# Stage 3 of a fused two-layer kernel: the third norm's products in the next tile, the weight pieces in other groups, the token scale later, the last stage's first loads earlier

## The edit

The third norm's products move from group 36 of the next tile to group 0 of the one after it (for the last two tiles: group 38 of tile 4, and after it). The pieces get other groups. The norm's mean, variance and subtractions come one group later, the token scale's steps one to five groups later, and the quantizing products at group 23 and not 19. The last tile's mean goes behind the last stage's first group. The last stage's first loads (`cw`, `cb`, the tokens of its first tile) are issued in stage 3, for which its buffers change places; the rounded tokens pass in float32 between GpSimd and VectorE.

```diff
@@ slots()
-                        n = int((j >= 11 and j % 3 < 2, j % 4 < 3)[t]) if t < 2 else int(
-                            j in (7, 8, 9, 10, 18, 26, 27, 28, 29, 30, 31))
+                        n = int((j >= 9, j >= 4 and j % 3 < 2)[t] if t < 2 else 9 <= j < 23)
                     else:
-                        n = 2 if j >= 34 else 0
+                        n = (2 if 34 <= j < 39 else 0) if t < 2 else 2 if 34 <= j < 38 else 0
@@ p3_sync
+            e.wait_ge(S["dqp"], 6 * DCH)
+            e.dma_start(cw[:], io["cw"].rearrange("p c t -> p (c t)")).then_inc(S["p4cw"], 16)
+            e.dma_start(cb4[:], io["cb"]).then_inc(S["p4cw"], 16)
...
+                    if t == NT - 1 and j == 33:
+                        p4_load(e, 0)
@@ p3_gpsimd
-                    if t and j == 36:
+                    if t >= 2 and j == 0:
+                        gpsimd_n3(e, t - 2)
+                        gpsimd_x_spill(e, t - 2)
+                    if t == NT - 1 and j == 38:
                         gpsimd_n3(e, t - 1)
                         gpsimd_x_spill(e, t - 1)
-                    if t >= 2 and j == 19:
+                    if t >= 2 and j == 23:
                         gpsimd_x_mult(e, t - 2)
@@ gpsimd_x_integer
-            e.tensor_scalar(Xq(ch, t), Xc(ch, t * ST, (t + 1) * ST), MAGIC, MAGIC, ALU.add,
-                            ALU.subtract).then_inc(S["x3mg"], 1)
+            xs = Xc(ch, t * ST, (t + 1) * ST)
+            e.tensor_scalar(xs, xs, MAGIC, MAGIC, ALU.add, ALU.subtract).then_inc(S["x3mg"], 1)
@@ vector_x_round
-            e.tensor_tensor(Xq(ch, t), Xq(ch, t), r1b[:], ALU.mult).then_inc(S["x3ts"], 1)
+            e.tensor_tensor(Xq(ch, t), Xc(ch, t * ST, (t + 1) * ST), r1b[:], ALU.mult).then_inc(S["x3ts"], 1)
@@ p3_tensor
-                    if t and j == 1:
+                    if t and j == 2:
                         tensor_ln_mean(e, LNE["3", t - 1])
-                    if t and j == 9:
+                    if t and j == 10:
                         tensor_ln_var(e, LNE["3", t - 1])
...
-                    if t >= 2 and j == 14:
+                    if t >= 2 and j == 18:
                         tensor_x_max(e, t - 2, LNE["3", t - 1])
-                    if t >= 2 and j in (16, 18):
-                        tensor_x_rows(e, t - 2, (j - 16) // 2)
-            tensor_ln_mean(e, LNE["3", NT - 1])
+                    if t >= 2 and j in (21, 23):
+                        tensor_x_rows(e, t - 2, (j - 21) // 2)
@@ tensor_tail
-            if i == 1:
+            if i == 0:
+                tensor_ln_mean(e, LNE["3", NT - 1])
+            if i == 3:
                 tensor_ln_var(e, LNE["3", NT - 1])
-            if i in (4, 10):
-                tensor_x_max(e, 3 + (i - 4) // 6, LNE["3", NT - 1])
...
+            if i in (8, 14):
+                tensor_x_max(e, 3 + (i - 8) // 6, LNE["3", NT - 1])
@@ p3_scalar and scalar_tail
-                        if j == 2:
+                        if j == 3:
                             scalar_ln_msq(e, ev)
...
-                    if t >= 2 and j in (17, 19):
-                        scalar_x_rows(e, t - 2, (j - 17) // 2)
+                    if t >= 2 and j in (22, 24):
+                        scalar_x_rows(e, t - 2, (j - 22) // 2)
@@ p3_vector
-                    if t and 3 <= j < 11:
-                        vector_ln_sub(e, LNE["3", t - 1], j - 3)
+                    if t and 4 <= j < 12:
+                        vector_ln_sub(e, LNE["3", t - 1], j - 4)
...
-                    if t >= 2 and j == 12:
+                    if t >= 2 and j == 13:
                         vector_x_max(e, t - 2)
-                    if t >= 2 and j == 15:
+                    if t >= 2 and j == 18:
                         vector_x_scale(e, t - 2)
@@ vector_tail
-            for t, a in ((3, 11), (4, 18)):
+            for t, a in ((3, 15), (4, 23)):
@@ p4_sync and p4_load
-            e.wait_ge(S["p3gd"], 32 * NT)
...
-            p4_load(e, 0)
...
-                e.wait_ge(S["p3mm"], 40 * NT)
+                e.wait_ge(S["p3mm"], 40 * NT if t else 40 * NT - 8)
```

More of the change, by code:

```diff
@@ L282, in build_fused @@
             sb(s4, "p4pad0", [128, 360], F32)
-            xq = [sb(s4, f"p4xq{i}", [128, DCH * TW], BF16) for i in range(2)]
-            cw = sb(s4, "cw4", [128, 96], F32)
+            acc = sb(s4, "p4acc", [128, DCH * TW // 2], F32)
+            xq1 = sb(s4, "p4xq1", [128, DCH * TW], BF16)
             cwm = sb(s4, "cwm4", [128, 96], F32)
-            cb4 = sb(s4, "cb4", [128, 32], F32)
             cmx = sb(s4, "p4cmx", [128, 16], F32)
             csum = sb(s4, "p4csum", [128, 8], F32)
-            sb(s4, "p4pad1", [128, 1536], F32)
+            sb(s4, "p4pad1", [128, 1664], F32)
             w1q = sb(s4, "p4w1q", [128, DCH * DH], F8)
-            sb(s4, "p4pad2", [128, 200], F32)
+            cw = sb(s4, "cw4", [128, 96], F32)
+            cb4 = sb(s4, "cb4", [128, 32], F32)
+            sb(s4, "p4pad2", [128, 72], F32)
             w2q = sb(s4, "p4w2q", [128, 32 * 1024], F8)
@@ L303, in build_fused @@
             rs4 = sb(s4, "p4rs", [128, OW], F32)
-            sb(s4, "p4pad3", [128, 56], F32)
-            acc = sb(s4, "p4acc", [128, 4 * OW], F32)
+            sb(s4, "p4pad3", [128, 40], F32)
+            xq = [sb(s4, "p4xq0", [128, DCH * TW], BF16), xq1]
             ps_mu4 = ps(s4, "p4mu", [128, 512])
@@ L1601, in p3_tensor @@
                         tensor_wmean(e)
-                    if t >= 2 and j == 14:
+                    if t >= 2 and j == 18:
                         tensor_x_max(e, t - 2, LNE["3", t - 1])
-                    if t >= 2 and j in (16, 18):
-                        tensor_x_rows(e, t - 2, (j - 16) // 2)
-            tensor_ln_mean(e, LNE["3", NT - 1])
+                    if t >= 2 and j in (21, 23):
+                        tensor_x_rows(e, t - 2, (j - 21) // 2)
         def tensor_tail(e, i):
-            if i == 1:
+            if i == 0:
+                tensor_ln_mean(e, LNE["3", NT - 1])
+            if i == 3:
                 tensor_ln_var(e, LNE["3", NT - 1])
-            if i in (4, 10):
-                tensor_x_max(e, 3 + (i - 4) // 6, LNE["3", NT - 1])
[L1613 to L1616, removed]
+            if i in (8, 14):
+                tensor_x_max(e, 3 + (i - 8) // 6, LNE["3", NT - 1])
+            if i in (9, 15):
+                tensor_x_rows(e, 3 + (i - 9) // 6, 0)
+            if i in (10, 17):
+                tensor_x_rows(e, 3 + (i - 10) // 7, 1)
             if i == 28:
@@ L1650, in p3_scalar @@
                             scalar_ln_cast(e, ev, 7)
-                        if j == 2:
+                        if j == 3:
                             scalar_ln_msq(e, ev)
-                        for ch in {2: (0,), 3: (1, 2), 4: (3,), 5: (4, 5), 6: (6, 7)}.get(j, ()):
+                        for ch in {3: (0,), 4: (1, 2), 5: (3,), 6: (4, 5), 7: (6, 7)}.get(j, ()):
                             scalar_ln_square(e, ev, ch)
@@ L1672, in p3_scalar, with scalar_tail @@
                     e.activation(warm[:], eps_ln[:], AF.Silu)
+            scalar_ln_cast(e, LNE["3", NT - 1], 7)
+        def scalar_tail(e, i):
             ev = LNE["3", NT - 1]
[L1674 to L1680, removed]
+            if i == 0:
+                scalar_ln_msq(e, ev)
+            if i < 2:
+                for ch in range(4 * i, 4 * i + 4):
+                    scalar_ln_square(e, ev, ch)
+            if i == 4:
                 scalar_ln_third(e, NT - 1, 0)
                 scalar_ln_third(e, NT - 1, 1)
[L1683 to L1686, removed]
+            if i in (9, 11):
+                scalar_x_rows(e, 3, (i - 9) // 2)
+            if i in (16, 18):
+                scalar_x_rows(e, 4, (i - 16) // 2)
         def vector_gate(e, t, j):
@@ L1718, in p3_vector @@
                     vector_gate(e, t, j)
-                    if t and 3 <= j < 11:
-                        vector_ln_sub(e, LNE["3", t - 1], j - 3)
-                    if t and j == 11:
+                    if t and 4 <= j < 12:
+                        vector_ln_sub(e, LNE["3", t - 1], j - 4)
+                    if t and j == 12:
                         vector_ln_var(e, LNE["3", t - 1])
@@ L1726, in p3_vector @@
                         vector_wmean(e)
-                    if t == 2 and j == 21:
+                    if t == 2 and j == 26:
                         vector_x_ends(e, 0)
-                    if t >= 2 and j == 12:
+                    if t >= 2 and j == 13:
                         vector_x_max(e, t - 2)
-                    if t >= 2 and j == 15:
+                    if t >= 2 and j == 18:
                         vector_x_scale(e, t - 2)
@@ L1753, in vector_tail @@
         def vector_tail(e, i):
-            if i == 0:
-                vector_x_max(e, 3)
-            if i == 2:
+            if i == 4:
                 vector_ln_var(e, LNE["3", NT - 1])
[L1758 to L1765, removed]
+            if 1 <= i < 5:
```

(15 more changed lines are left out.)

## The computation

```python
x = _layernorm(x + _L0_attn_ref(x, ...))
x = _layernorm(x + _L0_ffn_ref(x, ...))
x = _layernorm(x + _L1_attn_ref(x, Wu, bu, Wv, bv, Wo, bo, zero, pos))   # stage 3
x = _layernorm(x + _L1_ffn_ref(x, w1, conv_w, conv_b, w2))              # last stage

# _L1_attn_ref
xn = _simple_rmsnorm(x)
u, v = silu(xn @ Wu.T + bu), silu(xn @ Wv.T + bv)        # 2048 wide
out = (u * toeplitz_causal_fft(v, zero, pos)) @ Wo.T + bo + x

# _L1_ffn_ref: both products with quantized tokens and ternary weights
act_quant(x) = clip(round(x * s), -128, 127) / s,   s = 127 / max|x| over a token
weight_quant(w) = clip(round(w * k), -1, 1) / k,    k = 1 / mean|w|
h = silu(depthwise_conv3(bit_linear(x, w1)) + b)         # 4096 wide
out = bit_linear(h, w2)
```

## The kernel as it stood

| | before |
|---|---|
| time, median of 3 | 1997.81 us (1994.77 to 2032.77) |
| profiled execution | 1992.16 us, span 1990.1 us |
| PE busy | 1499.8 us (75%) |
| DVE busy | 1073.0 us (54%) |
| ACT busy | 962.0 us (48%) |
| POOL busy | 768.9 us (39%) |
| a piece's first pass on POOL (L1510) | 802 ns mean |
| a piece's cast on ACT (L1518) | 628 ns mean |
| mean granted TensorE clock of the slowest core | 0.879 |

### Its profile

One profiled execution on the slowest core, in us unless ns is written; L12 is line 12 of the kernel. 1 busy time (PEld: TensorE's weight loads), 2 busy tenths in 40 slices (PEclk: granted clock), 3 DMA queues, 4 the chain that ended last, 5 costly groups with the idle time before them and its releaser, 6 DMA issues.

```text
span 1990.1 us, 28956 instructions; the slowest of 8 cores (1955.0 to 1990.1 us)
## 1 busy us (share of the span) xinstructions
PE 1499.8 (75%) x8772; PEld 824.4 (41%) x8772; DVE 1073.0 (54%) x1665; ACT 962.0 (48%) x1539; POOL 768.9 (39%) x705
## 2 busy tenths in 40 slices
PE   0565356778888969897968578565677899999995
PEld 0354342334434435444534244232443455555552
DVE  0322217667777856655755656532767646564712
ACT  0201214578668747446844454433336465656541
POOL 1142443012232220036665728464634442616174
PEclk9976665888989979898989788787888999999997
DMA  9699895356767689485541422537240000201022
GB/s 254 100 169 179 181 198 155 95 131 195 234 194 235 190 195 245 82 168 145 146 114 34 129 73 69 131 121 167 88 103 18 18 0 1 60 26 59 11 56 79
DMA packets 120393, 241.17 MB, mean 121 GB/s; under 512 B 11728, under 2 KB 59424, under 8 KB 116016
## 3 DMA queue, kind: packets, MB, share of 16 engines
q1 hardware_dynamic: 96112, 168.02, 29.0%
q0 software_dynamic: 17552, 62.30, 17.7%
q10 hardware_dynamic: 6576, 9.00, 1.8%
HBM read 246.82 MB, written 37.87 MB: 143 GB/s over the span
## 4 chain that ended last, share of the span: by engine, by line
PE 35%; DMA 17%; issue 12%; ACT 11%; DVE 11%; POOL 9%; another core or an unknown queue 3%; SPq 1%; DVEq 1%; POOLq 0%; ACTq 0%
PE p4pm L1881 11%; DMA sbf<-sTe_i 5%; PE psm L920 5%; PE psm L898 4%; PE p4pm L1869 4%; PE psm L1582 3%; DMA wq<-w 3%; DMA wst<-w2T_i 2%; DVE p4acc L1974 2%; ACT p4acc L2089 2%; POOL X L1546 2%; ACT p4c L2098 2%; POOL X L1432 2%; DMA xr<-xpre_i 2%
## 5 line engine op out<-in xcount | busy, mean ns | idle before, releaser
L1869 PE MATMUL p4pm<-p4xq,p4w1q 128*128 128x416 bf16 (+1 forms) x1280 | 247.7, 349 | 53.9 <-DVE p4acc L1974 44.4
L688 POOL TENSOR_TENSOR tst<-tst,sbf 128x512 f32<-128x512 f32 x96 | 124.1, 1312 | 407.8 <-ACT tst L679 407.8
L1974 DVE SCALAR_TENSOR_TENSOR p4acc<-p4pm,cwm,p4acc 128x412 f32<-128x412 f32 (+1 forms) x320 | 186.6, 637 | 85.0 <-ACT p4acc L2089 84.7
L1881 PE MATMUL p4pm<-p4ch,p4w2q 128*128 128x412 f16 (+1 forms) x1280 | 226.8, 336 | 0.0
L1869 PEld LDWEIGHTS p4pm<-p4xq,p4w1q 128*128 128x128 fp8e4 x1280 | 124.1, 100 | 173.1 <-issue 91.8
L898 PE MATMUL psm<-xa,w2b 128*128 128x412 bf16 x960 | 185.9, 353 | 4.8 <-DVE Y L1000 4.1
L920 PE MATMUL psm<-VB,w2b 128*128 128x412 bf16 x960 | 183.0, 348 | 7.3 <-ACT VB L1115 3.8
L2204 POOL TENSOR_TENSOR p4tmp<-p4c,p4s 128x824 f32<-128x824 bf16 (+1 forms) x80 | 140.4, 1782 | 83.4 <-ACT p4s L2105 75.4
L1881 PEld LDWEIGHTS p4pm<-p4ch,p4w2q 128*128 128x128 fp8e4 x1280 | 123.9, 97 | 97.3
L1510 POOL TENSOR_SCALAR wring<-wring,wscale 128x512 f32<-128x512 f32 x128 | 102.6, 802 | 142.7 <-DMA wring<-w2T_i 75.9
L1518 ACT ACTIVATE w<-wring 128x512 fp8e4<-128x512 f32 x128 | 80.0, 628 | 157.3 <-POOL wring L1512 93.4
(11 more groups left out here) (207 smaller groups left out, 2777.2 us busy)
## 6 DMA issues: line engine op xcount, KB each, us to landing
qb<-qTw_i SPq DMA_DIRECT2D x96, 256.0 KB, 5.3
sbf<-sTe_i SPq DMA_DIRECT2D x96, 256.0 KB, 6.7
xbin<-xpre_i POOLq DMA_DIRECT2D x16, 1024.0 KB, 23.4
wst<-w1T_i SPq DMA_DIRECT2D x32, 512.0 KB, 7.9
wst<-w2T_i SPq DMA_DIRECT2D x32, 512.0 KB, 7.7
wring<-w1T_i SPq DMA_DIRECT2D x64, 256.0 KB, 3.6
wring<-w2T_i SPq DMA_DIRECT2D x64, 256.0 KB, 3.3
xr<-xpre_i POOLq DMA_DIRECT2D x12, 1024.0 KB, 24.5
```

Of the source, the lines that this page charges most:

```text
L688: e.tensor_tensor(t, t, sbf[half_slot(j)][:], ALU.mult).then_inc(S["dqs"], 1)
L1869: mm = e.matmul(ps4[g % 4][:, 0:ow(t) + 4], w1q[:, ch * DH + hc * 128:ch * DH + (hc + 1) * 128], xq[t % 2][:, ch * TW:ch * TW + ow(t) + 4] ...
L1881: mm = e.matmul(ps4[g % 4][:, 0:ow(t)], w2q[:, hc * 1024 + oc * 128:hc * 1024 + (oc + 1) * 128], cqh[t % 2][:, hc * OW:hc * OW + ow(t)], s ...
L1974: e.scalar_tensor_tensor(a, ps4[g % 4][:, 2 * k:2 * k + ow(t)], cwm[:, hc * 3 + k:hc * 3 + k + 1], a, ALU.mult, ALU.add).then_inc(S[f"p4t{ ...
```

## Measured

Faster: a run takes 6.1% less time than it did.

The changed kernel takes 1875.45 us (1869.87 to 1881.82) against 2000.14 us in the same comparison, in which the kernel before has one more run than above. One of its four runs, 2032.77 us, was in a slower state of the chip; without it the median is 1997.81 us, and the ratio goes by that: 0.9387, 95% interval 0.9351 to 0.9423, a gain of 122 us. The profiled execution took 1878.36 us (before 1992.16).

What follows compares the result with a forecast made beforehand. TensorE was taken to wait, not be full, held by GpSimd's order of work. Savings of 65 + 7 + 25 + 10 + 8 less 24 made 91 us, giving 1907 us, range 1875 to 1948.

Steps and rivals of the forecast that it cites:

- The norm's mean: TensorE's waits for the third norm's mean at tile boundaries in stage 3: 79.1 us falls to about 14, 65 saved.
- the late quantizing products: GpSimd's 22 us of quantizing products, starting four groups later, still push the last pieces: a cost of 10 us.
- The early load: Loading the last stage's first input before stage 3's last tile ends saves its 7.0 us wait.
- The token scale: Token scale four groups later: takes most of TensorE's 21.1 + 12.3 us of waits, about 25 us saved.
- The gates: With no pieces in the last middle groups, 10 of TensorE's 25.3 us of waits on gates go.
- The clock: TensorE comes back slower after the waits, eight matmuls taking 2.91 us against 1.4 elsewhere; perhaps 8 us saved.
- the way to no gain: Consecutive pieces cost 3 us, not 2; tiles 0 and 2 to 4 slip 15 to 25 us each; within 2% 0.06.
- the set-off: Costs of 24 us in stage 3: 14 for runs of one piece a group, 10 for later quantizing products.

## Looking back

### Why the prediction was right, and which of its terms were not

The prediction was 1907 us with a range of 1875 to 1948; the time is 1875.45 us, inside by half a microsecond. That it fell inside is luck: two of its four runs, 1869.87 and 1872.55 us, lie below the range, and the gain of 122 us was put too low at 91. It said that TensorE in stage 3 waits rather than works, and that the order of GpSimd's work makes it wait. That held, but one part of the order was given the wrong sign, the late quantizing products (below). The main cause of the gain is this order: GpSimd has two blocks, 22 us of quantizing products and about 10 us of norm products, and both stood ahead of weight pieces which ScalarE needs in its own order. The change put the pieces ahead of both, where GpSimd would otherwise have stood idle (60.6 us for the token scale in three tiles before, 1.6 us after). GpSimd's busy time in a tile stayed at 65 us while the tile went from 115.3 to 85.3 us. From the start of stage 3 to the column sums of w2, early in the last stage, the changed kernel takes 505.4 us where the old one took 624.5; this stretch holds the whole gain. With one part put back at a time, this stretch grows by 61.7 us for the norm's products, by 64.8 for the piece slots and by 54.2 for the token scale with the quantizing products. With the token scale put back but the quantizing products left behind the pieces, 31 of those 54 us stayed gained.

These three add up to 181 us, more than 119: the parts hold one another up. Moved alone in the old kernel, the norm's products gave 41.8 us in this stretch, and a ratio of 0.9838 for the whole time, some 32 us. That the norm's mean now stands one group later, and what that is worth, was not measured by itself.

That a wait in one slot holds all behind it is seen in a timeline: with the token scale at its old place ScalarE waited 18.98 us for one piece, the silu behind it came late and TensorE stood 11.60 us. The Trainium skill, page "PSUM — Partial Sum Buffer", section "Engine vs sequencer instructions", says that the queues of ScalarE, VectorE and GpSimd are strictly first in, first out; the trace agrees.

Point by point, for the five tiles on core 6 (a wait before, after):

- The norm's mean, 65 us expected: 79.1 to 15.9, 63.2 us; with 3.4 of a fifth wait that now stands in the last stage it is 59.8. Near enough. I left 3 us at each boundary; it is 4.5 to 5.7 us at three of them and 0.9 at the first.
- The early load, 7 us expected: the 7.0 us of wait went, and 0.9 us on VectorE stands there now. But put back late in the new kernel it made the stretch 5.2 to 20.8 us longer on the eight cores, 12.7 at the median, since the boundary's wait that covered the stores ahead of it is gone. Too small: what it was worth was judged in the old kernel's company.
- The token scale, 25 of 33.4 us expected: failed in size. 13.1 of the 33.4 us lay in the last stage's first step, where nothing was gained (85.5 and 85.6 us, VectorE busy for 67.6 and 62.7 of them). Of the 20.3 us in the tiles 11.9 went. That the quantizing products, later, would let the pieces pass was not in this term. I had counted their move as a cost of 10 us; put back at their old group, ahead of four pieces, they made the stretch 30.8 us longer (559.6 against 528.8, the token scale early in both).
- The gates, 10 of 25.3 us expected: 25.3 to 2.5, 22.8 us. Too small. The output part of a tile took 22.4 us, was 34.9 us before.
- The clock, 8 us expected: half of what it was. Without all waits the five tiles took 396.0 us before (539.0 less 143.0) and 377.2 after (419.7 less 42.5), 18.8 us less for the same matmuls but eight of the last mean (2.9 us), so about 16. The granted clock of tiles 2 to 4 was 0.87, 0.84 and 0.79 and is 0.96: after the wait of 18.84 us eight matmuls took 2.90 us, elsewhere 1.56, the lower and the higher of TensorE's levels, 1.2 and 2.4 GHz. The Trainium skill, page "TensorE: Matmul & The Clock Gate", Part 1, says that a gate passes fewer of the clock's pulses when the array has not been busy; the trace agrees.
- Against it I set 24 us: 5 for tile 0's pieces, one in every group, 3 for each of tiles 2 to 4, and 10 for the last pieces being pushed by the late products. This is the step that failed most. Tile 0 lost 12.2 us, 9.6 of it at one wait of TensorE for a cast that stood behind pieces (10.5 us, 0.9 before). Nor was it GpSimd's pace that held them, 1.6 us a piece against 1.4 a group: ScalarE waited 1.8 to 4.3 us for a store ahead of each of six casts, which came 3.8 to 4.3 us apart. With the old slots back tile 0 took 79.6 us. So the way to no gain that I had named, that a piece's load, passes, cast and store in order would hold runs of pieces for 15 to 25 us a tile, was real for those six pieces of tile 0 alone. In tiles 2 to 4 no such cost is seen: they take 85.0 to 85.3 us, of which 7.3 to 8.4 us is wait, and though the quantizing products stand four groups later they start 49 us into tile 2 and not 58, since GpSimd no longer stands idle ahead of them.

Found in sum, in the tiles: 63.2 for the mean, 6.1 for the load, 11.9 for the scale, 22.8 for the gates and 18.8 without waits, less 9.6 for tile 0's new wait, and 6.1 of small waits that I had not listed (VectorE's `xn` 5.2 to 1.5, the second norm's squares 3.4 to 1.2, a silu 1.8 to 1.6): 119.3 us, where 91 were expected. The gates, the clock and the set-off were each too cautious; the token scale was counted too high.

### What to carry to other kernels

When an engine with spare time has a long block in program order, look at what stands behind the block and at how long the engine stands idle ahead of it: short work that another engine needs at once belongs there, and the idle time is the room for it (here 20 us a tile). Such moves are not worth a fixed sum each. Size them by the chain that they leave, not by the one that they find, and count the lower clock after each wait with the wait. A part that looks small in the old profile, like the load of 7.0 us here, can be worth more once its neighbours' waits are gone (12.7 us at the median core).

### What the runs showed of the hardware beyond what was expected

- The same pass of GpSimd over a piece took 0.69 us at one time and 1.32 to 1.40 us at another (L1510, the last eight pieces of tile 2 in the changed kernel); eight products of the norm took 8.41 to 10.82 us. What slows it was not looked into.
- The store of a piece, a DMA of 64 KB, landed in 2.3 us at the median in the changed kernel. In tile 0, where the DMA share is 0.80, ScalarE waited 1.8 to 4.3 us for a store before each of six casts in a row.
- TensorE's granted clock was 1.00 through the whole of tile 1 on all eight cores of the changed kernel (74 us, each core in its own window); the longest wait in it was 0.5 us on core 1 and 2.5 on core 2. In tile 3 on core 6, with a wait of 5.67 us, it was 0.96.
